# Attention over eight sequences: stacks filled from SBUF rather than through DRAM, and the initial transfers in another order

### Which function is being tuned?

```python
Q = relu(queries @ Wq.T + bq); K = relu(keys @ Wk.T + bk); V = relu(values @ Wv.T + bv)
Qh, Kh, Vh = split_heads(Q, K, V)              # 8 batches, 512 rows, 16 heads of 16 columns
scores = einsum('bhqd,bhkd->bhqk', Qh, Kh) / sqrt(16)
scores = where(key_mask == 0, NEG, scores)     # keys whose row sums to 0
scores = where(causal == 0, NEG, scores)
attn = softmax(scores) * query_mask
out = einsum('bhqk,bhkd->bhqd', attn, Vh) + queries
return gamma * (out - mean) / (std + EPS) + beta
```

### Which lines change?

The copy in DRAM goes. Each stack transfer reads one part of 64 projected columns from SBUF and writes 16 stack rows, now three rows apart, so the order of the rows in a stack is (column in head, block) in place of (block, column in head). So that 64 neighbouring rows of `parts` are what one transfer wants, the host orders the columns of the weights and biases of Q and K as (half, head of the pair, column, pair). A transfer of a high part waits for the high part alone. As `parts` is now read until the stacks have landed, ScalarE waits for a landed stack, not for the copy, before it overwrites a part. Stacks have a semaphore for each of K and Q. The first four transfers of fixed rows move from SyncE's queue to ScalarE's, and the loads of the second batch's context and `xT` move ahead of the second half's stacks.

```diff
-STACK_LOADS = 2 * 2 * len(K_PART) * 16
+STACK_LOADS = 2 * len(K_PART) * 16
...
-            def write_parts(o, b, hf):
-                sp.wait_ge(low_ready[o], nth(o, b, hf))
-                sp.dma_start(scratch[o][hf * P:(hf + 1) * P], parts[o][:].bitcast(F32)).then_inc(scratch_in[o], 16)
...
             def stack_half(o, b, hf):
                 if b >= 2:
                     sp.wait_ge(t_full, (b - 2) * STEPS + (hf + 1) * STEPS // 2)
-                sp.wait_ge(scratch_in[o], nth(o, b, hf) * 16)
-                for r, part in enumerate(K_PART if o == "K" else Q_PART):
+                sp.wait_ge(high_ready[o], nth(o, b, hf))
+                for r, part in sorted(enumerate(K_PART if o == "K" else Q_PART), key=lambda row: row[1]):
+                    if part == 1:
+                        sp.wait_ge(low_ready[o], nth(o, b, hf))
                     for s in range(2):
-                        sp.dma_start(stack[o][b % 2][s * SUB + r * DH:s * SUB + (r + 1) * DH,
-                                                     hf * 4:hf * 4 + 4, :].bitcast(F32),
-                                     scratch[o][hf * P:(hf + 1) * P, part]
-                                     .rearrange("(i s d) t -> s d i t", s=2, d=DH)[s]).then_inc(stack_in[hf], 16)
+
+                        first = s * SUB + r
+                        sp.dma_start(stack[o][b % 2][first:first + 3 * DH:3, hf * 4:hf * 4 + 4, :].bitcast(F32),
+                                     parts[o][s * SUB:(s + 1) * SUB, part, :].bitcast(F32)).then_inc(stack_in[o][hf], 16)
...
-            sp.wait_ge(fixed_ready, 2)
-            fix_rows(0)
-            write_parts("K", 0, 0)
-            write_parts("Q", 0, 0)
             stack_half("K", 0, 0)
             stack_half("Q", 0, 0)
             write_mask(0)
             stack_mask(0, 0)
-            write_parts("K", 0, 1)
-            write_parts("Q", 0, 1)
+            load_ctx(1)
+            load_xT(1)
             stack_mask(0, 1)
             stack_half("K", 0, 1)
             stack_half("Q", 0, 1)
-            load_ctx(1)
-            load_xT(1)
             load_x(0)
-            fix_rows(1)
+            fix_rows(sp, 1)
...
                 if b < B:
-                    write_parts("K", b, 0)
                     stack_half("K", b, 0)
-                    write_parts("Q", b, 0)
                     load_x(b)
                     stack_half("Q", b, 0)
...
-                    write_parts("K", b, 1)
                     if b + 1 < B:
                         load_ctx(b + 1)
                     stack_mask(b, 1)
                     stack_half("K", b, 1)
-                    write_parts("Q", b, 1)
...
                 n = nth(o, b, hf)
                 act.wait_ge(read[o], n)
                 if n > 1:
-                    act.wait_ge(scratch_in[o], (n - 1) * 16)
+
+                    act.wait_ge(stack_in[o][1 - hf], n // 2 * STACK_LOADS)
                 nc.scalar.activation(parts[o][:, 0, :], proj[o][:], ACT.Copy).then_inc(high_ready[o], 1)
...
             act.dma_start(b_sb["Q"][:], bq).then_inc(w_in["Q"], 16)
+            act.wait_ge(fixed_ready, 2)
+            fix_rows(act, 0)
...
                 if m % 10 == 0:
-                    pe.wait_ge(stack_in[m // 10], (b + 1) * STACK_LOADS)
+                    for o in "KQ":
+                        pe.wait_ge(stack_in[o][m // 10], (b + 1) * STACK_LOADS)
...
+    def by_half(w):
+
+        return np.ascontiguousarray(w.reshape(-1, HALVES, 4, 2, DH).transpose(0, 1, 3, 4, 2).reshape(-1, D))
...
-        "wqT": np.ascontiguousarray(np.asarray(inputs["L0_xattn_Wq"]).T),
-        "wkT": np.ascontiguousarray(np.asarray(inputs["L0_xattn_Wk"]).T),
+        "wqT": by_half(np.asarray(inputs["L0_xattn_Wq"]).T),
+        "wkT": by_half(np.asarray(inputs["L0_xattn_Wk"]).T),
```

More of the change, by code:

```diff
@@ L152, in xattn @@
         parts = {"K": sb("parts_k", [P, PARTS, S], F32R), "Q": sb("parts_q", [P, PARTS, S], F32R)}
-        scratch = {o: nc.dram_tensor(f"scratch_{o}", (D, PARTS, S), F32, kind="Internal").ap() for o in "KQ"}
         stack = {o: [sb(f"stack_{o}{i}", [P, PAIRS, S], F32R) for i in range(2)] for o in "KQ"}
@@ L203, in xattn @@
         xT_in = sem("xT_in")
-        x_in = sem("x_in")
+        x_in = [sem(f"x_in{i}") for i in range(2)]
         made = {k: sem(f"made_{k}") for k in PER_BATCH}
@@ L222, in xattn @@
         low_ready = {o: sem(f"low_ready_{o}") for o in "KQ"}
-        scratch_in = {o: sem(f"scratch_in_{o}") for o in "KQ"}
-        stack_in = [sem(f"stack_in{i}") for i in range(2)]
+        stack_in = {o: [sem(f"stack_in_{o}{i}") for i in range(2)] for o in "KQ"}
         query_ready = sem("query_ready")
@@ L257, in transposed, with fix_rows @@
             return (b, j) if 0 <= b < B else (None, j)
+        def fix_rows(eng, i):
+            for s in range(2):
+                for o in "KQ":
+                    rows = fixed[o].shape[0]
+                    first = s * SUB + COARSE
+                    eng.dma_start(stack[o][i][first:first + rows, :, :].bitcast(F32),
+                                  fixed[o][:].unsqueeze(1).to_broadcast([rows, PAIRS, S])).then_inc(fixed_in[i], 16)
         block = ctx.enter_context(nc.Block())
@@ L281, in load_x @@
                     sp.wait_ge(query_ready, b - 1)
-                sp.dma_start(x_sb[b % 2][:], x[b].rearrange("(n p) d -> p n d", p=P)).then_inc(x_in, 16)
-            def write_parts(o, b, hf):
-                sp.wait_ge(low_ready[o], nth(o, b, hf))
-                sp.dma_start(scratch[o][hf * P:(hf + 1) * P], parts[o][:].bitcast(F32)).then_inc(scratch_in[o], 16)
+                sp.dma_start(x_sb[b % 2][:], x[b].rearrange("(n p) d -> p n d", p=P)).then_inc(x_in[b % 2], 16)
             def stack_half(o, b, hf):
@@ L322, in stack_mask @@
                                  .to_broadcast([1, PAIRS // 2, S])).then_inc(mask_in[hf], 16)
[L324 to L331, removed]
             load("K", (w_sb["K"][:], wkT.rearrange("(c p) n -> p c n", p=P)), (b_sb["K"][:], bk))
@@ L458, in addend @@
                                            uniform[:].unsqueeze(2).to_broadcast([P, NT, D]), ALU.mult))
-                pool.wait_ge(x_in, (b + 1) * 16)
+                pool.wait_ge(x_in[b % 2], (b // 2 + 1) * 16)
                 g.tensor_tensor(base[:], base[:], x_sb[b % 2][:], ALU.add).then_inc(base_ready, 1)
@@ L665, in query_masks @@
             def query_masks(b):
-                dve.wait_ge(x_in, (b + 1) * 16)
+                dve.wait_ge(x_in[b % 2], (b // 2 + 1) * 16)
                 steps.done(v.tensor_reduce(x_total[:], x_sb[b % 2][:], AX.X, ALU.add))
@@ L914 @@
         "x": np.ascontiguousarray(inputs["x"]),
-        "wqT": np.ascontiguousarray(np.asarray(inputs["L0_xattn_Wq"]).T),
-        "wkT": np.ascontiguousarray(np.asarray(inputs["L0_xattn_Wk"]).T),
+        "wqT": by_half(np.asarray(inputs["L0_xattn_Wq"]).T),
+        "wkT": by_half(np.asarray(inputs["L0_xattn_Wk"]).T),
         "wvT": np.ascontiguousarray(np.asarray(inputs["L0_xattn_Wv"]).T),
-        "bq": np.ascontiguousarray(np.asarray(inputs["L0_xattn_bq"]).reshape(HALVES, P).T),
-        "bk": np.ascontiguousarray(np.asarray(inputs["L0_xattn_bk"]).reshape(HALVES, P).T),
+        "bq": np.ascontiguousarray(by_half(np.asarray(inputs["L0_xattn_bq"])).reshape(HALVES, P).T),
+        "bk": np.ascontiguousarray(by_half(np.asarray(inputs["L0_xattn_bk"])).reshape(HALVES, P).T),
         "bv": np.ascontiguousarray(inputs["L0_xattn_bv"]),
```

### Where does the old version spend its time?

How to read it: one execution, slowest core, us unless ns; L and a number is a source line. 1 busy time by engine, 2 the same in 40 slices (tenths; PEclk the granted TensorE clock), 3 DMA queues, 4 the chain that set the end, 5 groups by cost and what they waited for, 6 DMA issues and landing times.

```text
span 480.0 us, 9697 instructions
## 1 busy us (share of the span) xinstructions
PE 391.8 (82%) x3752; PEld 208.2 (43%) x3752; DVE 317.3 (66%) x647; ACT 243.7 (51%) x321; POOL 199.9 (42%) x172
## 2 busy tenths in 40 slices
PE   2803378799999989999999999999999997988750
PEld 1401144355555554545454545454545453543320
DVE  0202186366958995899589958985799589875316
ACT  0500111465566566656665666566656564665641
POOL 8520013315442439243925292529261924053150
PEclk9965595799999999999999999999999997997785
DMA  6579959498638853986297729871888174010002
GB/s 181 139 97 187 197 108 180 128 180 160 117 111 189 158 124 112 212 144 159 94 223 150 160 85 218 158 166 61 231 151 180 44 163 67 4 45 4 1 1 88
DMA packets 33550, 62.13 MB, mean 129 GB/s; under 512 B 4800, under 2 KB 11616, under 8 KB 33504
## 3 DMA queue, kind: packets, MB, share of 16 engines
q1 hardware_dynamic: 31808, 57.05, 55.7%
q0 software_dynamic: 1008, 3.67, 2.2%
q10 hardware_dynamic: 688, 0.79, 0.5%
HBM read 39.19 MB, written 20.99 MB: 125 GB/s over the span
## 4 chain that ended last, share of the span: by engine, by line
PE 42%; DVE 25%; issue 10%; DMA 9%; ACT 5%; POOL 4%; SPq 4%; DVEq 0%; POOLq 0%; ACTq 0%
PE ps_side L782 10%; PE ps_o L866 9%; DVE block_max L641 9%; PE ps_s L818 8%; PE ps_t L843 7%; SPq L294 3%; ACT probs L517 3%; DVE mean L702 3%; DMA scratch_K<-parts_k 2%; DVE squares L700 2%; DMA ctxT_sb<-in_ctxT 2%; PE ps_t L849 2%; PE ps_s L824 2%; PE ps_side L775 2%; PE ps_side L797 2%
## 5 line engine op out<-in xcount | busy, mean ns | idle before, releaser
L641 DVE TENSOR_REDUCE block_max<-ps_s 128x8 f32<-128x1024 f32 x160 | 193.1, 1219 | 99.9 <-PE ps_s L824 99.0
L517 ACT ACTIVATE probs<-ps_t 128x1024 f32<-128x1024 f32 x160 | 163.8, 1023 | 111.1 <-PE ps_t L849 110.9
L818 PE MATMUL ps_s<-stack_K,stack_Q 53*128 53x384 f32 (+3 forms) x512 | 83.1, 384 | 24.5 <-issue 14.2
L843 PE MATMUL ps_t<-stack_Q,stack_K 55*128 55x384 f32 (+3 forms) x512 | 81.4, 376 | 15.5 <-ACT probs L517 11.8
L866 PE MATMUL ps_o<-probs,v_op 128*32 128x512 f32 (+3 forms) x1024 | 93.1, 460 | 0.1
L818 PEld LDWEIGHTS ps_s<-stack_K,stack_Q 53*128 53x128 f32 x512 | 42.3, 192 | 89.8 <-issue 54.4
L466 POOL TENSOR_TENSOR acc<-acc,base 128x256 f32<-128x256 f32 x32 | 23.2, 726 | 93.5 <-DVE acc L684 92.0
L428 POOL TENSOR_TENSOR parts_k<-proj_k,parts_k 128x512 fp32r<-128x512 f32 x14 | 17.9, 1279 | 90.8 <-ACT parts_k L541 90.7
L843 PEld LDWEIGHTS ps_t<-stack_Q,stack_K 55*128 55x128 f32 x512 | 42.8, 195 | 27.5 <-ACT probs L517 22.8
L782 PE MATMUL ps_side<-ctxT_sb,wk_sb 128*128 128x512 f32 x60 | 34.5, 704 | 23.3 <-DMA ctxT_sb<-in_ctxT 13.8
L849 PE MATMUL ps_t<-triangle,select 64*128 64x128 bf16 (+1 forms) x640 | 43.9, 216 | 0.0
(11 more groups left out here) (99 smaller groups left out, 439.0 us busy)
## 6 DMA issues: line engine op xcount, KB each, us to landing
stack_K<-scratch_K SPq DMA_DIRECT2D x96, 128.0 KB, 4.5
stack_Q<-scratch_Q SPq DMA_DIRECT2D x96, 128.0 KB, 4.5
scratch_K<-parts_k SPq DMA_DIRECT2D x16, 512.0 KB, 4.0
scratch_Q<-parts_q SPq DMA_DIRECT2D x16, 512.0 KB, 5.9
ctxT_sb<-in_ctxT SPq DMA_DIRECT2D x8, 512.0 KB, 4.6
x_sb<-in_x SPq DMA_DIRECT2D x8, 512.0 KB, 7.2
xT_sb<-in_xT SPq DMA_DIRECT2D x7, 512.0 KB, 6.7
out<-y POOLq DMA_DIRECT2D x7, 512.0 KB, 3.4
```

The costliest lines, as they stand in the source:

```text
L517: nc.scalar.activation(probs[:, slot:slot + 2, :], ps_t[:], ACT.Exp, scale=SCALE).then_inc(p_ready, 1)
L641: v.tensor_reduce(dst, ps_s[n % 2][:].rearrange("p b (c k) -> p (b c) k", k=P), AX.X, ALU.max)\
L818: mm(banks[:, s, c:c + w], q_s[rows, pair, tile * P:(tile + 1) * P], k_s[rows, pair, 0:w], start=(k == 0), stop=False, skip_group_check=True)
L843: mm(ps_t[:, s, c:c + w], k_s[rows, pair, tile * P:(tile + 1) * P], q_s[rows, pair, S - w:S], start=(k == 0), stop=False, skip_group_check ...
```

### How fast was the old version?

| | |
|---|---|
| median of 3 | 481.76 us |
| the profiled execution | 481.74 us, span 480.0 us |
| TensorE busy | 391.8 us (82%) |
| VectorE busy | 317.3 us (66%) |
| ScalarE busy | 243.7 us (51%) |
| GpSimd busy | 199.9 us (42%) |
| DMA, mean | 129 GB/s, 62.13 MB |
| HBM read, written | 39.19 MB, 20.99 MB |

### What did the forecast say?

TensorE was taken as the limit from 84 to 430 us, transfers in the first 60 us; 6.5 us from first scores plus 12 from the order, less 1 for new waits, gave 481.8 - 17.5, about 464 us, range 457 to 471.

### What happened to the run time?

Run time went down by 4.4%.

The kernel after takes 459.27 us (median of 4, 456.49 to 461.06) against 481.86 us before (481.64 to 481.98): ratio 0.9561, interval 0.9502 to 0.962 (the two medians alone give 0.953).

What follows compares the result with a forecast made beforehand.

Steps and rivals of the forecast that it cites:

- First scores 5 to 8 us earlier: Start of the run: without the DRAM copy (4.71 us), loads begin earlier with less ahead of them; counted as 6.5 us.
- the larger term: Second batch's context, issued ahead of the second half's loads, lands near 36 us; some 12 of TensorE's 13.78 us wait saved.
- Steady stretch unchanged: After the start, the steady stretch should not change, because its transfers have a step or more of slack.
- 1 us for new waits: ScalarE may write the next high part only once the previous half's stack has landed; 1 us allowed as loss.
- Transfers within SBUF much slower: Strongest way to slower: ScalarE's wait delays each batch's projection 1 us, 18 us of start lost, 490 us; slower: chance 0.03.

### Why was the prediction right, and where its reasons were not?

The main cause of the 22.6 us (481.86 to 459.27) is a lighter DMA queue up to the first transposed scores (`ps_t`), which start at 63.47 us in place of 85.36. It is lighter for two reasons: stack transfers that write rows three apart land sooner (2.9 to 3.3 us after their issue in the median, with 16 neighbouring rows 4.4 to 6.5), and the copies through DRAM are gone; the number of stack transfers is the same. The order of the loads comes third and pays only on top of both. The change was measured with each of these three parts on or off, eight kernels in all. Writing the stack rows three apart, with the copy in DRAM kept, ran at 0.9827 of the time before; dropping the copy, with 16 neighbouring rows kept, at 0.9824; both without the reordering at 0.9656, close to the product of the two (0.9654); all of it at 0.9561. Loading the second batch's context earlier, alone, ran at 0.9986 (interval 0.9956 to 1.0015): no gain that can be told from noise.

That the time fell into the predicted range is in part luck. The prediction put 5.5 us on everything but the order (6.5 for the first scores less 1 for new waits) and 12 us on the order. Measured, everything but the order brought about 16.5 us (3.44% of 479.5), and the order on top about 4.6: two errors of opposite sign.

- **First scores 5 to 8 us earlier, near 30.5 us: right, and only in part for its reason.** They came at 30.57. The prediction took the gain from the copy's 4.71 us and from fixed rows out of the way. The loads did begin 5.20 us earlier (15.45 in place of 20.65), but the twelve stack issues took 9.44 us (15.45 to 24.89) in place of 5.52, which gave 3.92 back. The rest is the mask row behind them, which landed 2.67 us after its issue and not 7.94. That is the spread of the rows: in the four kernels whose transfers write 16 neighbouring rows the mask took 7.00 to 7.94 us, in the four that write rows three apart 2.60 to 3.41, whether the stacks came from DRAM or from SBUF. Dropping the copy alone brought the first scores from 37.01 to 34.63 us, spreading the rows alone to 34.68, both together to 30.44. The prediction gave the stride no term at all.
- **The context's order, "the larger term", 12 of 13.78 us: the step that failed.** TensorE's wait for the second batch's context did vanish. But moved up in the kernel before, with nothing else changed, the load took that wait from 13.78 to 1.15 us, and TensorE then stood 12.03 us for the row maxima, a small transfer that the first transposed scores need and that SyncE issues after the next batch's copies and stacks in its program. On top of both other parts the order was worth 0.9656 - 0.9561, about 4.6 us of 479.5 (the two intervals just touch, 0.9609 to 0.9703 and 0.9502 to 0.962; the first transposed scores came 7.25 us earlier, at 63.47 in place of 70.72). Without it, faster transfers already cut the wait for the context to 7.9 us. The 12 us were counted at a wait that all three parts shorten; what each is worth could not be read from that one wait.
- **Two chains, not one.** The first transposed scores need TensorE's own steps and the maxima from SyncE's queue. In the kernel before the first of these ended at 82.9 us and the second at 85.4: shortening either alone meets the other. The wait of 2.45 us on the second was in the trace before and was small only because the first was nearly as late. After, they end at 62.2 and 63.5. SyncE's still holds 11.6 us (39.58 to 51.14) of issues for the second buffer's fixed rows, gamma and beta, ahead of the next batch's stacks, whose high part of K was ready at 39.51; putting them elsewhere was not tried, and by these two ends it could bring the first transposed scores forward by 1.24 us at most.
- **Steady stretch unchanged: right.** Between ScalarE's second and last copy of the maxima it is 333.25 us before and 333.21 after, with a DMA share of 0.61 and 0.31.
- **1 us for new waits: not seen as a loss.** ScalarE waited 2.05 and 2.60 us for landed stacks in the first 28 us, mostly while TensorE was idle for the mask anyway, once more for 0.59 us near 39 us, and not after that.
- **Transfers within SBUF much slower: did not happen.** With rows three apart a stack transfer landed in a median of 2.9 to 3.0 us from SBUF and 3.2 to 3.3 us from DRAM; with 16 neighbouring rows, which the kernel after does not write, in 5.1 to 6.5 and 4.4 to 4.6.
- **Not foreseen: 4.7 us of the profiled 25.3 come later**, 3.87 between ScalarE's first and second copy of the maxima and 0.86 in the tail. Of the 3.87, 2.98 us are the same 174 matmuls, busy for less time at a granted clock of 0.82 in place of 0.72. Before, TensorE's granted clock fell from 1.00 to 0.50 at 71.5 us, within 3.08 us of idle that ended at 72.60, was 1.00 again from 81.7 and 0.50 from 85.2 to 92.0, once more from the end of an idle time, the wait of 2.45 us for the maxima. After, it fell to 0.50 once around this stretch, near 50.7 us, within 3.09 us of idle that ended at 52.08, was 1.00 from 60.9, and stayed there through the wait of 1.24 us. In the tail the clock is 0.68 in both, and why it is shorter is open. The projection of Q's second half before:

```profile
88.26 3.78 PE L782 MATMUL ps_side<-xT_sb,wq_sb 128*128 128x512 f32 x4
```

and the same work after:

```profile
65.67 1.99 PE L771 MATMUL ps_side<-xT_sb,wq_sb 128*128 128x512 f32 x4
```

Not settled: what the move of the fixed rows to ScalarE's queue, and sending high parts before the low ones, add by themselves; both came with the missing copy.

### What carries over to other kernels?

Before pricing a wait, ask what the engine will meet next once it is gone: here 12 us saved at one transfer were waited in full at another from the same in-order queue, and the saving paid only once the queue had been shortened for both. When a small transfer lands late behind large ones, look at which rows the large ones write: spreading 16 rows over 48 made the queue's work for the same bytes 43% less (29.6% against 51.6% of the engines' time). It cost another row order and, where the source was DRAM, longer issues (twelve in 7.7 us in place of 5.5). A queue that waits in program order for a copy's landing delays everything behind it: with rows three apart, the early context and the copies kept, SyncE stood 3.91 and 3.55 us for two copies ahead of the maxima, and TensorE then waited 7.1 us for these. So a copy can be dear by the waits that it puts into the issuing program.

### What did the runs show of the hardware that was not expected?

- **The rows written changed the speed of a transfer.** With 16 neighbouring rows, twelve transfers of 128 KB began to be issued at 20.65 us and the mask behind them landed at 34.13, about 1.1 us for each. With rows three apart most went out 0.64 us apart and the mask landed 2.6 to 3.4 us behind the last. From SBUF the same 39.88 MB took 51.6% of the engines' time with 16 neighbouring rows and 29.6% with rows three apart; with the copy in DRAM the same 57.05 MB took 55.7% and 41.1%. Why was not shown, and no run here varied the rows in other ways.
- **A stack issue got longer by its shape**: mostly 0.43 us, and 0.47 us from one to the next, from DRAM into neighbouring rows; mostly 0.60 and 0.64 us once either the source was SBUF or the rows were three apart. Why was not isolated.
- **The same program varied by 1%.** The four runs after took 456.49 us at a mean granted clock of 0.939, 458.98 at 0.938, 459.56 at 0.934 and 461.06 at 0.932. A higher clock went with less time in these four, but not everywhere: of the kernel before with the order alone changed, one run took 477.21 us at 0.922 and another 479.27 at 0.93. What makes the difference is open.
